# The last layer's projection, normalisations and centroid scores, moved into the first layer's tile pipeline

## What was changed

The function `attn_post` is removed. `post_gate` is renamed to `attn_post`, and both layers call it; the last layer now takes its branches for `last`. These are unrolled over 32 tiles, have the lags of the first layer's stage (scores nine steps behind the load, the rows' store twelve), three product buffers in place of four, two buffers for the second turn in place of one, eight slots for the second statistics in place of four, the rows' store on SP's queue instead of ScalarE's, and one copy of all 32 tiles' scores at the end instead of one per batch. The arithmetic of a tile is the same.

```diff
-def attn_post(nc,tag,ao,w_d,x_in,ident_d,x_out=None,z=None,bias_d=None,g_d=None,b_d=None,cent_d=None,rows_d=None,scores=None):
...
-def post_gate(nc,tag,ao,w_d,x_in,ident_d,x_out=None,z=None,gate=None,bias_d=None,g_d=None,b_d=None,cent_d=None,rows_d=None,scores=None):
+def attn_post(nc,tag,ao,w_d,x_in,ident_d,x_out=None,z=None,gate=None,bias_d=None,g_d=None,b_d=None,cent_d=None,rows_d=None,scores=None):
...
-            post_gate(nc,"post0",ao,w_out0,x,ident,x_out=x1,z=z,gate=(logits,scaled,held))
+            attn_post(nc,"post0",ao,w_out0,x,ident,x_out=x1,z=z,gate=(logits,scaled,held))
```

More of the change, by code:

```diff
@@ L606, in _ @@
                     for i in range(2): act.wait_ge(stored[i],16)
-def attn_post(nc,tag,ao,w_d,x_in,ident_d,x_out=None,z=None,bias_d=None,g_d=None,b_d=None,cent_d=None,rows_d=None,scores=None):
[L611 to L711, removed]
-                def normal_done(b,u):
-                    act.wait_ge(f_ready,1).then_inc(f_ready,-1)
-                    act.sem_inc(stats2_free,1)
-                def norm_turned(b,u):
-                    act.wait_ge(t2_full,1).then_inc(t2_full,-1)
-                    nc.scalar.activation(nT[:,u%2],T2[:,0:DIM],ACT.Copy).then_inc(nT_ready,1)
-                    act.wait_ge(n_keep,1).then_inc(n_keep,-1)
-                    act.dma_start(rows_of(rows_d,b,u),rows[:,u%RL].rearrange("p i d -> p (i d)")).then_inc(n_stored[u%RL],16)
-                pipelined(act,[turned,None,normal_y,None,normal_x]+([normal_done,norm_turned] if last else []))
-            @block.vector
-            def _(dve):
-                if last:
-                    nc.vector.memset(ones[:],1.0).then_inc(half_done,1)
-                    dve.wait_ge(consts,NCONST)
-                V=nc.vector
-                def x_of(b,u): return rows[:,u%RL,2] if last else xo[:,u%R]
-                def step(at):
-                    y,x,n,c=at(0),at(2),at(4) if last else None,at(7) if last and at(7) and at(7)[1]==TILES-1 else None
-                    count=0
-                    if x:
-                        dve.wait_ge(t_ready,1).then_inc(t_ready,-1)
-                        dve.sem_inc(y_free,1)
-                    if y:
-                        dve.wait_ge(y_full,1).then_inc(y_full,-1)
-                        V.bn_stats(s1[:,y[1]%R,0:6],Y[:,y[1]%4,0:DIM]).then_inc(dve_done,1); count+=1
-                    if x:
-                        r=x[1]%R
-                        dve.wait_ge(x_loaded[x[1]%RL],16).then_inc(x_loaded[x[1]%RL],-16)
-                        dve.wait_ge(stats2_free,1).then_inc(stats2_free,-1)
-                        kept=n_stored[x[1]%RL] if last else x_stored[r]
-                        dve.wait_ge(kept,16).then_inc(kept,-16)
-                        V.tensor_tensor(x_of(*x),t[:,r],xt[:,x[1]%RL],ALU.add).then_inc(dve_done,1); count+=1
-                    if n:
-                        r=n[1]%R
-                        dve.wait_ge(root_given,1).then_inc(root_given,-1)
-                        V.scalar_tensor_tensor(out=n1[:,r%2],in0=x_of(*n),scalar=s2[:,r,6:7],in1=gm[:],op0=ALU.subtract,op1=ALU.mult).then_inc(dve_done,1); count+=1
-                    if count: dve.wait_ge(dve_done,count).then_inc(dve_done,-(count))
-                    count=0
-                    if x: dve.sem_inc(x_free,1)
-                    if y: V.bn_aggr(s1[:,y[1]%R,6:8],s1[:,y[1]%R,0:6]).then_inc(dve_done,1); count+=1
-                    if x: V.bn_stats(s2[:,x[1]%R,0:6],x_of(*x)).then_inc(dve_done,1); count+=1
-                    if n:
-                        r=n[1]%R
-                        dve.wait_ge(n_turned,1).then_inc(n_turned,-1)
-                        V.scalar_tensor_tensor(out=rows[:,n[1]%RL,0],in0=n1[:,r%2],scalar=s2[:,r,11:12],in1=bm[:],op0=ALU.mult,op1=ALU.add).then_inc(dve_done,1); count+=1
-                    if count: dve.wait_ge(dve_done,count).then_inc(dve_done,-(count))
-                    count=0
-                    if n: dve.sem_inc(n_ready,1); dve.sem_inc(n_keep,1)
-                    if y:
-                        r=y[1]%R
-                        V.tensor_scalar(s1[:,r,8:9],s1[:,r,7:8],LN_EPS,None,ALU.add).then_inc(dve_done,1); count+=1
-                        V.tensor_scalar(s1[:,r,9:10],s1[:,r,7:8],LN_EPS,None,ALU.add).then_inc(dve_done,1); count+=1
-                    if x: V.bn_aggr(s2[:,x[1]%R,6:8],s2[:,x[1]%R,0:6]).then_inc(dve_done,1); count+=1
-                    if c:
-                        dve.wait_ge(sc_full,1).then_inc(sc_full,-1)
-                        V.tensor_copy(scores[:,:,bass.ds(c[0]*TILES,TILES)],SC[:,0:TILES*EXPERTS].rearrange("p (t e) -> p e t",e=EXPERTS)).then_inc(dve_done,1); count+=1
-                    if count: dve.wait_ge(dve_done,count).then_inc(dve_done,-(count))
-                    if y: dve.sem_inc(var1,1)
-                    if c: dve.sem_inc(sc_free,1)
-                    if x:
-                        r=x[1]%R
-                        V.tensor_scalar(s2[:,r,8:9],s2[:,r,7:8],LN_EPS,None,ALU.add).then_inc(dve_done,1)
-                        V.tensor_scalar(s2[:,r,9:10],s2[:,r,7:8],1.0+LN_EPS,LN_EPS*LN_EPS,ALU.mult,ALU.add).then_inc(dve_done,1)
-                        dve.wait_ge(dve_done,2).then_inc(dve_done,-2)
-                        dve.sem_inc(var2,1)
-                stepwise(dve,7 if last else 2,step)
-                for stored in n_stored if last else x_stored: dve.wait_ge(stored,16)
```

## The computation

```python
# x: the residual stream; ao: the concatenated heads of the last attention
y      = ao @ o_w.T + o_b
x      = x + _layernorm(y)                    # residual after attention
feat   = _layernorm(x)                        # input of the experts
norm   = layer_norm(feat, ln_g, ln_b)         # normalised twice, with gain and bias
scores = norm @ centroids.T                   # 8 experts; balanced assignment follows
```

## Where the time went without the edit

| what | value |
|---|---|
| time, median of 3 runs | 3332.83 us (3326.93 to 3336.69) |
| time of the profiled execution | 3330.74 us |
| its span | 3329.0 us |
| mean granted TensorE clock | 0.904 of full speed |
| busy: TensorE, VectorE, ScalarE, GpSimd | 2685.7, 1965.9, 1609.3, 968.8 us |
| first layer's stage: first and last start of a product | 1009.2 and 1078.8 us |
| last layer's stage: first and last start of a product | 2748.4 and 2888.7 us |

### One profiled run, no edit

One profiled execution on the slowest core, in us unless ns is written; L12 is line 12 of the kernel. 1 busy time (PEld: TensorE's weight loads), 2 busy tenths in 40 slices (PEclk: granted clock), 3 DMA queues, 4 the chain that ended last, 5 costly groups with the idle time before them and its releaser, 6 DMA issues. The chain is left out here.

```text
span 3329.0 us, 62821 instructions
## 1 busy us (share of the span) xinstructions
PE 2685.7 (81%) x16332; PEld 1589.0 (48%) x16333; DVE 1965.9 (59%) x4549; ACT 1609.3 (48%) x2512; POOL 968.8 (29%) x1660
## 2 busy tenths in 40 slices
PE   8699999999987289964899596888888878628877
PEld 5333333333335278844688443444444435415554
DVE  3478888788757733346433363667776745456640
ACT  3277777777777234333333253566666653302112
POOL 1411111111116345520355364222222204303333
PEclk9699999999999589975899898999999996659999
DMA  6500010101006012232122284111111104322231
GB/s 166 177 20 19 19 24 14 26 13 26 19 4 196 15 56 67 67 106 72 46 70 68 75 226 128 24 26 26 26 26 26 26 24 137 115 74 83 92 100 62
DMA packets 365545, 215.06 MB, mean 65 GB/s; under 512 B 284766, under 2 KB 345698, under 8 KB 364647
## 3 DMA queue, kind: packets, MB, share of 16 engines
q1 hardware_dynamic: 235688, 110.84, 12.4%
q10 hardware_dynamic: 111808, 50.34, 5.3%
q0 software_dynamic: 17920, 52.46, 5.0%
HBM read 129.13 MB, written 85.98 MB: 65 GB/s over the span
## 5 line engine op out<-in xcount | busy, mean ns | idle before, releaser
L339 ACT ACTIVATE att_pr<-att_S 128x1024 f32<-128x1024 f32 (+1 forms) x896 | 835.9, 941 | 426.1 <-ACTq L346 423.2
L379 DVE TENSOR_REDUCE att_mparts<-att_S 128x2 f32<-128x1024 f32 x640 | 776.9, 1225 | 168.8 <-DVEq L375 165.1
L255 PE MATMUL att_S<-att_qT,att_kT 64*128 64x512 f32 (+3 forms) x1792 | 429.8, 472 | 45.3 <-PEq L250 44.1
L271 PE MATMUL att_OP<-att_pr,att_vn 128*32 128x512 f32 (+3 forms) x3584 | 450.8, 564 | 1.0 <-PEq L265 0.7
L243 PE MATMUL att_S<-att_kT,att_qT 64*128 64x512 f32 (+3 forms) x1792 | 390.3, 430 | 75.7 <-PEq L237 65.9
L255 PEld LDWEIGHTS att_S<-att_qT,att_kT 64*128 64x128 f32 x1792 | 174.7, 184 | 470.0 <-issue 458.8
L179 POOL COPY att_vn<-att_raw 128x256 f32<-128x256 f32 x64 | 25.4, 398 | 1147.9 <-POOLq L178 1147.9
L243 PEld LDWEIGHTS att_S<-att_kT,att_qT 64*128 64x128 f32 x1792 | 187.8, 190 | 174.5 <-issue 168.6
L385 DVE CUSTOM_DVE_ANT_0 att_unused<-att_S,att_mask 128x128 f32<-128x128 f32 (+3 forms) x512 | 228.3, 488 | 69.6 <-DVEq L375 69.6
L1257 POOL DMA_INDIRECT experts_xs<-scaled,ffn_source x144 | 140.5, 975 | 316.9 <-PEq L1288 143.8
L1354 DVE COPY experts_y<-experts_Y 128x256 f32<-128x256 f32 x144 | 61.1, 424 | 220.7 <-DVEq L1353 220.7
(11 more groups left out here) (317 smaller groups left out, 4907.2 us busy)
## 6 DMA issues: line engine op xcount, KB each, us to landing
qkv<-qkv_y ACTq DMA_DIRECT2D x64, 384.0 KB, 3.3
att_raw<-qkv SPq DMA_DIRECT2D x96, 256.0 KB, 3.3
rows<-post_rows ACTq DMA_DIRECT2D x32, 384.0 KB, 2.8
ffn_w<-in_w ACTq DMA_DIRECT2D x12, 1024.0 KB
ao<-att_aon SPq DMA_DIRECT2D x32, 256.0 KB, 2.9
post_at<-ao SPq DMA_DIRECT2D x64, 128.0 KB, 3.1
rms_rows<-mixed SPq DMA_DIRECT2D x32, 256.0 KB, 3.6
qkv_rows<-mixed SPq DMA_DIRECT2D x32, 256.0 KB, 2.9
```

What stands on the lines that cost most here:

```text
L255: mm=pe.matmul(S[:,b,h,f:512],kT[r,s,kt*128:kt*128+128],qT[r,s,c*512+f:c*512+512],start=True,stop=not diag)
L271: mm=pe.matmul(OP[32*j:32*j+32,f:512],vn[:,s,kt,h,:],pr[:,n%4,h,f:512],start=kt<2,stop=g in last_groups,skip_group_check=True)
L339: nc.scalar.activation(pr[:,n%4,:,f:512],S[:,ring["e",n],:,f:512],ACT.Exp,scale=exp_scale).then_inc(s_free[ring["e",n]],1)
L379: nc.vector.tensor_reduce(mparts[:,s,:,2*qt+half],S[:,b,:,0:width(qt,half)],AX.X,ALU.max).then_inc(end,1)
```

## On the chip

Change in run time: -1.7%.

The changed kernel takes 3275.25 us (median of 4 runs, 3272.14 to 3277.94), the kernel before 3331.05 us beside it (3326.93 to 3336.69): a ratio of 0.9833, 95% interval 0.9817 to 0.9849, or 56 us less. In the profiled executions the span fell from 3329.0 to 3270.4 us.

The account below looks back on a forecast made before the run. Bound before: TensorE at its low clock, in turns with VectorE's lock-step waits, in the last layer's stage. Products 95 us (87 + 8) in place of 140, drain 2 us less: 3333 - 46 = 3287 us, range 3273 to 3308.

Parts of the forecast that it names:

- the stage's products from 140 to 95 us: Last layer's stage between attention and experts: 31 steps in 87 us plus 8 us at the low clock, 95 in place of 140.
- 2 us off the drain: End of the last layer's stage, after its products: shorter steps there were to give back 2 us.
- TensorE at its low clock, in turns with the lock-step waits of VectorE: Claimed bound of the last layer's old stage: 4.4 us a tile at best at clock 0.50; neither engine full at 1.00.
- The step of 2.8 us: New last-layer stage at full clock: 2.8 us a tile including some 8% of waiting, so 31 steps take 87 us.
- The sum of instructions: New last-layer stage, per tile at full clock: TensorE 2.5 to 2.6 us, VectorE 2.4 us, counted from instruction times.
- The 8% of waiting: New last-layer stage: some 8% of waiting, as in the first layer, giving 2.8 us a tile.
- The 8 us for the low clock at the start: Start of the last layer's stage, after idle TensorE: some four tiles at 4.4 us or more at clock 0.50 add 8 us.
- The clock afterwards: Last layer's stage after its start: TensorE about 90% busy, enough to hold the full clock.
- The slower kernel of 3363 us: Rival, last layer's stage: TensorE starves, clock stays 0.50, 5.5 us a tile, 31 steps 170 us; chance of slower 0.03.

## Review

### Why the prediction was right, and which of its terms were not

The prediction was 3287 us in a range of 3273 to 3308, with a 0.93 chance of a faster kernel; the measured 3275.25 us lie in the range, near its low end. It took the stage's products from 140 to 95 us, and 2 us off the drain (from the last product to the last score copy); its terms add up to 47 us and not to the 46 it wrote. In the profiled executions the products went from 140.3 to 93.2 us and the drain from 20.4 to 14.4. Another 3.3 us lie ahead of the stage and 2.2 behind it, where no term stood. The program there is the same, and over the eight traces of this case the stage began between 2742.8 and 2751.0 us, and what follows the last score copy took 415.0 to 425.1 us, so these 5.5 us are not shown to be a gain of the change.

**The main cause.** A step is the time from VectorE's statistics of one tile to those of the next. In the stage before, VectorE issued its eleven small operations of a step in four rounds and waited at the end of each until all of the round were done; a step took 3.95 us, 1.36 of it idle, with TensorE at its full clock and not full. The new program waits for the one operation that the next one reads, and a step takes 2.52 us with next to no idle time. Four kernels with the stage written out as 32 tiles and one score copy at the end, each against the kernel before beside it, show the weight of this: with the old lags and rounds 8 us less, with the old lags and single waits 33, with all that is new but rounds put back (three group waits a step of 3.81 us) 20, and the changed kernel 56. So the single waits are worth 25 us with the old lags and 36 with the new, of which up to 9 are a wait for GpSimd's roots that the rounds put back brought with them. What else is new (lags, buffers, stores, order of operations) is worth 12 us with rounds and 23 with single waits. The gain is not a sum of independent parts: once VectorE's step is short, the clock decides, since a step at the low clock takes 4.75 us on TensorE alone: 0.8 us more than the old step, but 2.2 more than the new one.

**What bounds the stage before.** The prediction named "TensorE at its low clock, in turns with the lock-step waits of VectorE". That gave the low clock too much weight. Of the 31 steps before, 14 take the 3.95 us of VectorE's rounds to within 0.01 and six more up to 4.30; in the same stage with one score copy, all that the low clock added to them was some 5 us. The prediction also overlooked a wait of TensorE at the first tile of each batch, until VectorE has copied out the scores of the batch before: 13.6 us in four gaps, and three steps of over 8 us. With that wait taken out alone the kernel took 3320 us, 3 us less than the same stage written out with it (8.6 us by the stage in the two traces), so it was no large term by itself.

**The step of 2.8 us.** The sum of instructions gave 2.5 to 2.6 us for TensorE and 2.4 for VectorE, and that was right: the step is 2.52 us, with TensorE's records full and VectorE at 9.7 of 10 us. The 8% of waiting added on top, taken over from the first layer's stage, was not there. Thirty-one steps are 78 us, not 87.

**The 8 us for the low clock at the start.** This term was too small. The prediction let four tiles pass at the low clock; it lasted from the first product at 2745 us until about 2785, which is ten steps of 3.45 to 4.76 us. They take 37.7 us where ten steps of 2.52 would take 25.2: 12.5 us instead of 8. The two errors, 9 us too long for the steps and some 4 too short for the start, work against each other; with 2.6 us at the two ends of the products, 95 us came close to the 93.2 measured. That closeness is luck.

**The clock afterwards.** That the clock would then hold was right: 1.00 in every window from 2790 to 2840 us, with TensorE's records full. The Trainium skill, in TensorE: Matmul & The Clock Gate, Part 1, says that the throttled state is the default and that activity releases it. The trace agrees as far as that goes: 0.50 after the idle time ahead of the stage, and 1.00 later in a stretch that was full throughout. The slower kernel of 3363 us that the prediction set against itself (5.5 us a tile at the low clock; 14 instructions at 25 in 10 us are 5.6) needed a TensorE that starves; the changed kernel's trace shows no wait of TensorE at all during the products.

**The drain.** It was put at 2 us and gave 6: from the last bias product to the last score copy 20.4 us before, 14.4 after. Putting the rounds back made it 21.5 again, and the old stage with single waits had 17.4, so the shorter steps count here too.

The Trainium skill, in VectorE: DVE Perf Modes, section The DRAIN you can't avoid, says that the next operation does not start until the pipe is empty, but that one which is not held starts earlier. This case's trace shows the second: statistics that take 0.43 us are followed by the next operation 0.35 us after their start. The Trainium skill's section Two Vector instructions with no wait between them, on the same page, by which a held instruction starts only when every earlier one has finished, agrees with those 0.35 us if nothing was held there. Of a chain of eight copies the Trainium skill says, in the section on the DRAIN, that a semaphore after each cost nothing extra. That does not carry over to waits for a whole round: each shows 0.24 to 0.55 us of idle time here, and the measurement decides.

What stays open: how the 23 us are shared among the new lags, the second buffer for the turned tile, the stores on another queue, GpSimd's order and the one VectorE operation less. In the old stage with single waits and one copy, TensorE still waited 15 times, 11.5 us in all, for ScalarE's copy of the turned tile, and steps took 2.6 to 3.8 us at the full clock; this points at the lags, but no run changed them alone. Its shortest steps are 2.6 us with eleven operations, so the operation left out is worth no more than some 0.1 us a step. Nor was it tried whether TensorE or VectorE sets the 2.52 us; both are full.

### What to carry to other kernels

Where an engine runs many operations of 0.15 to 0.5 us, look in its timeline for idle time that repeats at the end of each group: here a wait for everything issued so far cost 0.24 to 0.55 us each time, and a wait for the one operation that is needed next, with independent operations in between, took it away (3.95 to 2.52 us a step, together with new lags). Count a new step by the instructions of a stage that already runs that way; here that gave 2.5 us and was right without any surcharge. Expect such a gain to shrink when another wait leaves TensorE idle: in the old stage, written out, single waits brought 12 us while TensorE still waited for the score copies and 25 with that wait gone.

### What the runs showed of the hardware that was not expected

In the changed kernel TensorE ran at 0.50 of its clock from 2745 to about 2785 us, although its records are full in every window of that stretch from 2750 us on (10.00 of 10 us). In the same place of the kernel before the clock was back at about 2772 us, with TensorE full until then too:

```profile
2770.00:2780.00 10.00, 7.74 (x35) 4.87 (x33) 6.82 (x28) 4.38 (x10) 5.26 (x11) 0.91 0.43 134
```

The eight traces of this case fall into two groups: the clock rose 23 to 26 us after the first product in five (the kernel before, its stage written out, with one copy, with one copy and single waits, and the changed kernel with rounds) and 38 to 40 us in three (the changed kernel, the same with a copy per batch, and the old stage with single waits). So the stretch at the low clock differs by some 15 us between kernels whose first five steps are alike (3.4 to 3.5 us each). In the first layer's stage of the kernel before, the window from 1010 to 1020 us, the first with products, already shows a mean of 0.80, and 1020 to 1030 shows 1.00. What made the difference was not found.

Two gaps of TensorE of at most 1.9 us each, 22 us apart in the same execution, had different consequences: the clock stayed at 1.00 behind one and fell to 0.50 for some 20 us behind the other. The kernel with these gaps, the changed kernel with a score copy per batch, had runs from 3270.8 to 3299.8 us, where the changed kernel without them lay within 6 us.
